# Two deformable convolutions and a window attention on one Trainium2 core: where the layers' weights are split and what a stage clears and loads first

## The chip, the cores and the metric

The kernel runs on one core of one Trainium2 chip. The metric is the time of one execution on the device in microseconds (us), the median of several runs. Engines are named as in the profile: PE is TensorE's matmul, PEld its weight load, DVE is VectorE, ACT is ScalarE, POOL is GpSimd, SP is SyncE, whose queue issues all transfers of this kernel. Lines (L389) are those of the kernel before.

## The reference

The input has 8 images of 256 channels and 28 x 28 pixels. Two modulated deformable convolutions of 3 x 3 taps follow each other, 256 to 1024 channels with a ReLU, then 1024 to 256; a layer of normalisations and window attention comes behind them, which the change does not touch. One deformable convolution is, cut to its core:

```python
offset = conv2d(x, w_p, b_p)                    # 18 channels: where each tap reads
m = sigmoid(conv2d(x, w_m, b_m))                # 9 channels: a weight for each tap
p = offset + p0 + pn                            # positions, bilinear weights g_* from their fractions
x_off = (g_lt * gather(q_lt) + g_rb * gather(q_rb) + g_lb * gather(q_lb) + g_rt * gather(q_rt)) * m
y = einsum('bchwn,ocn->bohw', x_off, w_c)       # w_c: 3 x 3 x channels in x channels out
```

## The kernel before

The program is five stages in a row, each a function of its own with a barrier of all engines behind it: `stage_norm` (normalisation, and the offsets of layer 1), `stage_layer1`, `stage_offsets2` (the offsets of layer 2), `stage_layer2`, `stage_attention`. Within a stage each engine has its own program, written out in order; semaphores order the engines among each other, and nothing is scheduled by a tool. When a stage begins, POOL raises each of the stage's semaphores once, one after the other, ahead of a second barrier.

Matmuls run in f16. To keep f32's precision, each f32 operand is split into a high half (f16) and a low half (what the first left over), and `three_passes` multiplies high by high, low by high and high by low. Operands are scaled by a power of two taken from their largest element, which DVE finds over the free dimension and POOL over the partitions (`partition_all_reduce`).

The weights of a layer are 18 slots of 128 x 1024 words. `Weights.load` brings them in as f32, two slots further on than their halves will stand (`W_LAG`), so the split can run in place: ACT writes the high half of slot c (`split_high`, L378 to L384), DVE the low half (`split_low`, L386 to L390), and ACT may be two slots ahead of DVE, no more. Semaphores `s_whi` and `s_wlo` count the slots. `stage_norm` splits layer 1's weights as its last step (L551, L578); `stage_offsets2` splits layer 2's (L1207, L1233) ahead of the offsets of the last image, which both engines have still to do.

The gather of a deformable convolution is a matmul, too: `Sampler` builds matrices of bilinear weights. `Sampler.load` spreads one block's positions over 112 partitions by two transfers (columns with masks `cm`, L678 and L683, and rows `row`, L680 and L685). For each block, ACT takes |column - q| (`dcol`, L714), DVE makes the hat function and multiplies the mask in (L743, L746); for each pair of a target and a source block, ACT takes |row - q| (L718), DVE multiplies both (`g`, L752), ACT writes the high half (L731) and DVE the low half (L765). Where all offsets are small, which a flag in SBUF says (`both_bands`, each engine reads it at a layer's start, L778), only neighbouring blocks are paired; this branch is the one that runs.

`stage_layer1` samples first and multiplies by the weights after (L1088 to L1096). Its SP loads the first image (`xt_of(0)`), then the positions. `stage_layer2` does it the other way round. For each image it goes through 7 units, one for each block of four rows, and in each through 5 steps of two taps (`YC`): PE multiplies the split block `hh` by the weights of the step (`products`, L1467 to L1481; step j uses slots 4 j to 4 j + 3, the last step two), ACT and DVE evict that as high and low halves `ys` (L1389, L1435), and PE samples it (`sample`). PE is one step ahead with `products`. In ACT's and DVE's programs the next unit's block of h (L1377, L1412) and its sampling matrices stand between the evictions.

`stage_offsets2` convolves the padded h, held as `hp` for two images in turn, with the offset weights `wo`. At its start POOL clears `wo` (L1172), takes the largest element of h (L1173), later clears the first image of `hp` (L1177); DVE clears the second image (L1183), makes the scale of h, and prepares the offset weights (`offset_weights_dve`, L399 to L419), of which ACT makes the high half (L431). SP loads the grid `p0n`, the bias, the offset weights `wo32`, then h in 56 blocks through three slots. Each block is split into the inside of `hp` by ACT (L1226) and DVE (L1196), 8 operations each; the clears give it its border of zeros. PE starts on an image when its 7 blocks are split.

## Time and profile before

| | |
|---|---|
| median of 3 runs | 4806.17 us (4805.86 to 4807.49) |
| the profiled execution | 4804.91 us, its span on the chip 4803.1 us |
| busy in the span: PE, PEld, DVE, ACT, POOL | 88%, 68%, 55%, 42%, 3% |
| PE's mean granted clock | 0.958 of full speed |
| transfers | 383.21 MB, 80 GB/s over the span |

The profiled execution's own time is 1.8 us over its span and 1.3 us below the median. The stages' first and last instructions give their stretches in the span: `stage_norm` to about 149 us, `stage_layer1` to 1690, `stage_offsets2` to 1964, `stage_layer2` to about 3650, the attention after that. Busy shares over the span mix stages with different limits, so they are read by stretch; the start of a row of the timeline is in us from the span's start, its second number is the busy time in us of the instructions that it merges, and brackets hold the idle time of the engine just before and what ended it.

### The profile page before, as it was taken

How to read it: one execution, taken by the hardware profiler on the slowest of the kernel's cores; microseconds unless marked ns; L12 is line 12 of the kernel's file. 1: busy time of each engine (PE TensorE's matmuls, PEld its weight loads, DVE VectorE, ACT ScalarE, POOL GpSimd, SP SyncE). 2: the span in 40 equal slices, each digit the busy share in tenths (PEclk: the TensorE clock that was granted, in tenths of full speed). 3: DMA queues.
4: the chain of work that ended last, by engine and by line, in shares of the span. 5: the costliest groups of instructions: out<-in, count | busy, mean ns of one | idle time of the engine just before them, and what ended most of it. 6: DMA issues, size and time to landing. Idle time of an engine off the chain costs nothing. (4 is left out here: it accounts for less than half of the span.)

```text
span 4803.1 us, 102555 instructions
## 1 busy us (share of the span) xinstructions
PE 4225.1 (88%) x44616; PEld 3256.9 (68%) x44616; DVE 2650.9 (55%) x3851; ACT 2038.2 (42%) x3298; POOL 166.7 (3%) x116
## 2 busy tenths in 40 slices
PE   5599999999999949699999999999995777777776
PEld 3398998988988935476666767666673555555554
DVE  7635435444444258544444443544444888888886
ACT  4534434334334247433333333333333655555553
POOL 0000000000000000000000000000000011101111
PEclk9799999999999979899999999999997999999998
DMA  5222222322222154312122131221212332333232
GB/s 195 76 71 74 84 57 77 89 63 77 69 66 76 36 185 129 96 50 86 44 80 83 38 105 46 90 64 57 90 31 77 90 85 69 86 87 92 78 89 54
DMA packets 158556, 383.21 MB, mean 80 GB/s; under 512 B 37798, under 2 KB 100758, under 8 KB 153932
## 3 DMA queue, kind: packets, MB, share of 16 engines
q1 hardware_dynamic: 158092, 376.50, 26.3%
q8 instruction: 355, 5.82, 0.5%
q14 instruction: 109, 0.89, 0.1%
HBM read 290.39 MB, written 66.18 MB: 74 GB/s over the span
## 5 line engine op out<-in xcount | busy, mean ns | idle before, releaser
L141 PE MATMUL m_ps_y<-weights,m_hh 128*112 128x512 f16 (+1 forms) x6720 | 1355.3, 358 | 41.5 <-DVE m_hh L1412 41.5
L141 PE MATMUL l_ps_h<-l_xo,weights 128*128 128x224 f16 (+1 forms) x13824 | 1197.3, 246 | 0.6 <-ACT l_h L989 0.6
L141 PEld LDWEIGHTS l_ps_h<-l_xo,weights 128*128 128x128 f16 x13824 | 1163.3, 96 | 34.8 <-issue 0.9
L141 PEld LDWEIGHTS m_ps_y<-weights,m_hh 128*112 128x112 f16 x6720 | 838.4, 130 | 473.9 <-DVE m_hh L1412 44.7
L1435 DVE TENSOR_TENSOR m_y<-m_ps_y,m_y 112x512 f16<-112x512 f32 x280 | 177.6, 637 | 712.2 <-ACT m_y L1389 712.2
L2181 PE MATMUL a_acc<-a_sm,a_v 112*64 112x392 f16 (+7 forms) x6720 | 478.6, 283 | 30.1 <-ACT a_raw L2022 29.5
L1389 ACT ACTIVATE m_y<-m_ps_y 112x512 f16<-112x512 f32 x280 | 154.2, 551 | 824.6 <-PE m_ps_y L141 824.6
L2037 ACT ACTIVATE a_sm<-a_ring 112x784 f16<-112x784 f32 (+3 forms) x448 | 310.7, 695 | 324.5 <-PE a_ring L2158 167.7
L1882 DVE TENSOR_TENSOR a_sm<-a_sm,a_mask 112x1008 f16<-112x1008 f16 (+10 forms) x672 | 417.0, 659 | 0.0
L1871 DVE SCALAR_TENSOR_TENSOR a_sm<-a_ring,a_sm 112x784 f16<-112x784 f32 (+3 forms) x448 | 359.0, 802 | 104.0 <-ACT a_sm L2037 102.1
L2181 PEld LDWEIGHTS a_acc<-a_sm,a_v 112*64 112x64 f16 x6720 | 318.6, 114 | 142.0 <-issue 38.0
L141 PE MATMUL l_ps_x<-l_gh,l_xt 112*128 112x504 f16 (+2 forms) x2400 | 359.2, 303 | 58.9 <-DVE l_gh L765 47.9
L141 PE MATMUL m_ps_o<-m_gh,m_y 112*128 112x280 f16 (+6 forms) x3888 | 377.3, 248 | 8.7 <-DVE m_y L1435 8.7
L2150 PE MATMUL a_ring<-a_stacks 128*64 128x392 f16 (+13 forms) x1792 | 224.6, 320 | 165.8 <-DVE a_sm L1871 156.6
L141 PEld LDWEIGHTS m_ps_o<-m_gh,m_y 112*128 112x128 f16 x3888 | 311.9, 97 | 78.9 <-DVE m_gh L765 12.1
L989 ACT ACTIVATE l_h<-l_ps_h,scale_w 128x224 f32<-128x224 f32 (+1 forms) x256 | 104.6, 419 | 586.1 <-PE l_ps_h L141 585.1
L141 PEld LDWEIGHTS l_ps_x<-l_gh,l_xt 112*128 112x128 f16 x2400 | 190.9, 98 | 184.6 <-issue 54.8
L765 DVE SCALAR_TENSOR_TENSOR m_gh<-m_g,m_gh 112x1008 f16<-112x1008 f32 x152 | 183.7, 1208 | 159.8 <-ACT m_gh L731 159.4
L765 DVE SCALAR_TENSOR_TENSOR l_gh<-l_g,l_gh 112x1008 f16<-112x1008 f32 x152 | 183.1, 1208 | 157.2 <-ACT l_gh L731 156.8
L731 ACT ACTIVATE l_gh<-l_g 112x1008 f16<-112x1008 f32 x152 | 158.6, 1043 | 260.2 <-DVE l_g L752 259.7
L731 ACT ACTIVATE m_gh<-m_g 112x1008 f16<-112x1008 f32 x152 | 158.4, 1042 | 234.2 <-DVE m_g L752 234.2
L2150 PEld LDWEIGHTS a_ring<-a_stacks 128*64 128x64 f16 (+1 forms) x1792 | 92.8, 111 | 241.9 <-DVE a_sm L1871 189.9
(172 smaller groups left out, 3851.7 us busy)
## 6 DMA issues: line engine op xcount, KB each, us to landing
l_cm<-pos_d SPq DMA_DIRECT2D x56, 882.0 KB, 6.5
m_cm<-pos_d SPq DMA_DIRECT2D x56, 882.0 KB, 6.0
h_d<-l_h SPq DMA_DIRECT2D x56, 448.0 KB, 3.2
o_h<-h_d SPq DMA_DIRECT2D x56, 448.0 KB, 3.4
m_h<-h_d SPq DMA_DIRECT2D x56, 448.0 KB, 3.5
l_row<-pos_d SPq DMA_DIRECT2D x56, 441.0 KB, 8.0
m_row<-pos_d SPq DMA_DIRECT2D x56, 441.0 KB, 6.7
q_d<-a_qh SPq DMA_DIRECT2D x16, 1176.0 KB, 5.1
```

The source lines that it names most:

```text
L141: mm = pe.matmul(out, lhs(a), rhs(b), start=start and i == 0, stop=stop and i == 2, skip_group_check=True)
L731: act.activation(out, shape(self.g[:, n % 3, :]), ACT.Relu).then_inc(k.s_ghi, 1)
L765: dve.scalar_tensor_tensor(lo, shape(self.g[:, n % 3, :]), 0.0, hi, ALU.max, ALU.subtract).then_inc(k.s_glo, 1)
L989: act.activation(hb[:, at:at + n, m, :], ps_h[:, m % 4, 0:n * BP].rearrange("p (r q) -> p r q", q=BP), ACT.Relu, scale=kept.scale_of("w1") ...
L1389: act.activation(ys[:, y % YS, 0, 0:nt * C], ps_y[:, y % YS, 0:nt * C], ACT.Copy).then_inc(k.s_yhi, 1)
L1435: dve.tensor_tensor(ys[:, y % YS, 1, 0:nt * C], ps_y[:, y % YS, 0:nt * C], ys[:, y % YS, 0, 0:nt * C], ALU.subtract).then_inc(k.s_ylo, 1)
L1871: dve.scalar_tensor_tensor(sm[:, slot(b, u), 2:4, 0:m], of_heads(u), 0.0, sm[:, slot(b, u), 0:2, 0:m], ALU.max, ALU.subtract).then_inc(k.s ...
L1882: dve.tensor_tensor(sm[:, slot(b, u), :, to:to + m], sm[:, slot(b, u), :, of:of + m], mask[:, at:at + m].unsqueeze(1).broadcast_to([BP, 4, ...
L2037: act.activation(sm[:, slot(b, u), 0:2, 0:width(0, u)], of_heads(u), ACT.Relu).then_inc(k.s_hi, 1)
L2150: mm = pe.matmul(bank[c:d, 0:m], stacks[:, 0, 2 * p + e, t * BP + c:t * BP + d], stacks[:, 1, 2 * p + e, row * S:row * S + m], start=True, ...
L2181: mm = pe.matmul(acc[64 * e:64 * (e + 1), w, into:into + m], v[:, t, 2 * p + e, of, :], sm[:, slot(b, u), 2 * half + e, at:at + m], start= ...
```

## The change

It has three parts.

In layer 1, the split of all 18 slots moves from the last step of `stage_norm` to the first of `stage_layer1`, on ACT and DVE, ahead of the reading of the flag; PE waits for all slots behind the sampling of the first two blocks. `stage_norm` now ends once the scale is there. SP issues the positions of the first block ahead of the first image.

In `stage_offsets2`, POOL takes the largest element of h first and clears only the 5 padding columns of `wo`; the clears of the two whole images of `hp` go, and DVE clears their borders instead, in eight operations behind the scale of h, counted by a new semaphore `s_edge` on which PE waits. The offset weights are loaded ahead of grid and bias. ACT splits the first block of h ahead of the offset weights.

In layer 2, the split leaves the end of `stage_offsets2` and moves into the first unit of the first image in `stage_layer2`, in the groups of slots that the five steps use: the first two groups ahead of the first sampling matrices, the others each behind an eviction. PE waits, in the first unit of an image, for the slots of each step; this is met at once from the second image on.

The hunks below touch, in this order, `Weights`, `stage_norm`, `stage_layer1` (SP, ACT, DVE, PE), `stage_offsets2` (SP, POOL, DVE, ACT, PE) and `stage_layer2` (ACT, then PE; DVE has the same calls with `split_low`).

```diff
-    def split_high(self, act, inv, k):
-        act.wait_ge(k.s_wscale, since(3))
-        for c in range(W_SLOTS):
+    def split_high(self, act, inv, k, begin, end):
+        for c in range(begin, end):
...
@@ -548,7 +547,7 @@
-            wts.split_low(dve, kept.inv_of("w1"), k)
+            dve.wait_ge(k.s_wscale, since(3))
...
-            wts.split_high(act, kept.inv_of("w1"), k)
...
@@ -933,8 +931,9 @@
+                smp.load(sp, 0, 0, pos_d)
                 xt_of(0)
-                done = 0
+                done = 1
...
+            wts.split_high(act, kept.inv_of("w1"), k, 0, W_SLOTS)
...
+            wts.split_low(dve, kept.inv_of("w1"), k, 0, W_SLOTS)
...
+                pe.wait_ge(k.s_wlo, since(W_SLOTS))
...
@@ -1143,17 +1146,20 @@
+        def edges(i):
+            all_ = hp[:, i].rearrange("p m h i j -> p (m h) i j")
+            return (all_[:, :, 0, :], all_[:, :, PADW - 1, :],
+                    all_[:, :, 1:PADW - 1, 0:1], all_[:, :, 1:PADW - 1, PADW - 1:PADW])
...
+            sp.dma_start(wo32[:], woff2).then_inc(k.s_wo, 16)
             sp.dma_start(p0n[:], consts["p0n"]).then_inc(k.s_const, 16)
             sp.dma_start(bo[:], boff2).then_inc(k.s_const, 16)
-            sp.dma_start(wo32[:], woff2).then_inc(k.s_wo, 16)
...
-            pool.memset(wo[:], 0.0).then_inc(k.s_zero, 1)
             pool.partition_all_reduce(kept.hmax[:, 1:2], kept.hmax[:, 0:1], 128, ABSMAX
                                       ).then_inc(k.s_hall, 1)
+            pool.memset(wo[:].rearrange("p h k o -> p (h k) o")[:, :, OFF:32], 0.0).then_inc(k.s_zero, 1)
             pool.memset(reach[:], 0.0).then_inc(k.s_zero, 1)
             offset_weights_pool(pool, maxes2, most2, k)
-            pool.memset(as_words(hp[:, 0]), 0.0).then_inc(k.s_zero, 1)
...
-            dve.memset(as_words(hp[:, 1]), 0.0).then_inc(k.s_zero, 1)
             dve.wait_ge(k.s_hall, since(1))
             power_of_two(dve, k.s_hscale, kept.hmax[:, 1:2], kept.scale_of("h"), kept.inv_of("h"))
+            for i in range(2):
+                for edge in edges(i):
+                    dve.memset(edge, 0.0).then_inc(k.s_edge, 1)
...
-            wts.split_low(dve, kept.inv_of("w2"), k)
+            dve.wait_ge(k.s_wscale, since(3))
             positions_dve(dve, B - 1, offs, p0n, pos, reach, k)
...
+            act.wait_ge(k.s_hscale, since(3))
+            high(0)
             offset_weights_act(act, wo32, wo, kept, k, "p2", "m2")
...
-            wts.split_high(act, kept.inv_of("w2"), k)
             offsets_act(act, B - 1, psB, osc[:, 1:2], bo, offs, msk, k)
...
             pe.wait_ge(k.s_wolo, since(2))
+            pe.wait_ge(k.s_edge, since(8))
...
@@ -1284,6 +1295,12 @@
+        PER_GROUP = 4096 // W_SLOT
+        def slots_of(j):
+            return PER_GROUP * j, min(W_SLOTS, PER_GROUP * (j + 1))
...
                     split(b, 0)
+                    for j in range(2) if first else ():
+                        wts.split_high(act, kept.inv_of("w2"), k, *slots_of(j))
                     smp.act(act, b, smp.plan.of_unit(0)[-1] + 1)
...
+                            if first and u == 0 and j + 2 < NY:
+                                wts.split_high(act, kept.inv_of("w2"), k, *slots_of(j + 2))
                             if ahead and j == 1:
                                 split(b, u + 1)
...
+                    if u == 0:
+                        pe.wait_ge(k.s_wlo, since(slots_of(j)[1]))
                     pe.wait_ge(k.s_ylo, since(earlier(b, y, YS, NY * U)))
```

How the instructions stand at three places follows; lines are those of the kernel that each fence belongs to, and `l_`, `o_` and `m_` ahead of a tile's name are layer 1, the second offset stage and layer 2. First ACT from the end of `stage_norm` into layer 1, before, up to the first |column - q|:

```order
L383 ACTIVATE weights<-weights,inv_w 128x1024 x18
L446 UNCONDITIONAL_BRANCH
L949 UNCONDITIONAL_BRANCH
L778 TENSOR_LOAD far
L778 ISA x2
L779 COMPARE_AND_BRANCH
L714 ACTIVATE l_dcol<-l_cm,negq_s 112x1008
```

And in the changed kernel:

```order
L445 UNCONDITIONAL_BRANCH
L948 UNCONDITIONAL_BRANCH
L382 ACTIVATE weights<-weights,inv_w 128x1024 x18
L776 TENSOR_LOAD far
L776 ISA x2
L777 COMPARE_AND_BRANCH
L712 ACTIVATE l_dcol<-l_cm,negq_s 112x1008
```

The 18 high halves, which stood ahead of the branch out of `stage_norm`, now stand behind the branch into layer 1 and ahead of the reading of the flag. Next DVE at the start of the second offset stage, before:

```order
L1183 MEMSET o_hp 128x7200
L129 TENSOR_SCALAR hmax<-hmax 128x1
L131 TENSOR_SCALAR scale_w<-hmax 128x1
L133 TENSOR_SCALAR inv_w<-scale_w 128x1
L403 TENSOR_REDUCE o_maxes<-o_wo 128x1 x2
L129 TENSOR_SCALAR o_most<-o_most 128x2
L131 TENSOR_SCALAR scale_w<-o_most 128x2
```

And in the changed kernel:

```order
L129 TENSOR_SCALAR hmax<-hmax 128x1
L131 TENSOR_SCALAR scale_w<-hmax 128x1
L133 TENSOR_SCALAR inv_w<-scale_w 128x1
L1192 MEMSET o_hp 128x16x15 x2
L1192 MEMSET o_hp 128x16x28 x2
L1192 MEMSET o_hp 128x16x15 x2
L1192 MEMSET o_hp 128x16x28 x2
L402 TENSOR_REDUCE o_maxes<-o_wo 128x1 x2
L129 TENSOR_SCALAR o_most<-o_most 128x2
L131 TENSOR_SCALAR scale_w<-o_most 128x2
L133 TENSOR_SCALAR inv_w<-scale_w 128x2
```

The clear of a whole image at the head is gone, and four rows of two border clears stand behind the scale of h, ahead of the largest offset weight. Last DVE at the start of layer 2, before (`m_hh` is the split block of h, `m_gh` the sampling matrices, `m_y` the evicted products):

```order
L1412 SCALAR_TENSOR_TENSOR m_hh<-m_h,inv_w,m_hh 128x896
L743 TENSOR_SCALAR m_dcol<-m_dcol 112x1008
L746 TENSOR_TENSOR m_col<-m_dcol,m_cm 112x1008
L752 SCALAR_TENSOR_TENSOR m_g<-m_drow,m_col 112x1008
L743 TENSOR_SCALAR m_dcol<-m_dcol 112x1008
L746 TENSOR_TENSOR m_col<-m_dcol,m_cm 112x1008
L752 SCALAR_TENSOR_TENSOR m_g<-m_drow,m_col 112x1008
L765 SCALAR_TENSOR_TENSOR m_gh<-m_g,m_gh 112x9x112 x2
L1435 TENSOR_TENSOR m_y<-m_ps_y,m_y 112x512 x2
L1412 SCALAR_TENSOR_TENSOR m_hh<-m_h,inv_w,m_hh 128x896
```

And in the changed kernel:

```order
L1434 SCALAR_TENSOR_TENSOR m_hh<-m_h,inv_w,m_hh 128x896
L388 SCALAR_TENSOR_TENSOR weights<-weights,inv_w 128x1024 x8
L741 TENSOR_SCALAR m_dcol<-m_dcol 112x1008
L744 TENSOR_TENSOR m_col<-m_dcol,m_cm 112x1008
L750 SCALAR_TENSOR_TENSOR m_g<-m_drow,m_col 112x1008
L741 TENSOR_SCALAR m_dcol<-m_dcol 112x1008
L744 TENSOR_TENSOR m_col<-m_dcol,m_cm 112x1008
L750 SCALAR_TENSOR_TENSOR m_g<-m_drow,m_col 112x1008
L763 SCALAR_TENSOR_TENSOR m_gh<-m_g,m_gh 112x9x112 x2
L1459 TENSOR_TENSOR m_y<-m_ps_y,m_y 112x512
L388 SCALAR_TENSOR_TENSOR weights<-weights,inv_w 128x1024 x4
L1459 TENSOR_TENSOR m_y<-m_ps_y,m_y 112x512
```

The 18 low halves, which stood in the stage ahead of this one, now stand in groups of 8 and 4 between the block of h, the sampling matrices and the evictions; the last 2 follow behind the third eviction.

## Rows read from the trace of the kernel before

**Rows 1.** Stretch of layer 2: us, PE, PEld, DVE, ACT, POOL busy, clock, DMA share.
```profile
2067.00:3650.00 1583.00, 1555.62 (x10087) 1083.54 (x10085) 689.42 (x767) 533.87 (x650) 0.00 (x0) 1.00 0.21 65
```

**Rows 2.** Timeline, stage 1's end to layer 1: start, us, engine, operation, [idle before].
```profile
124.82 0.15 DVE L133 TENSOR_SCALAR inv_w<-scale_w 128x1 int32<-128x1 int32 x1
...
126.26 22.49 DVE L389 SCALAR_TENSOR_TENSOR weights<-weights,inv_w 128x1024 f16<-128x1024 f32 x18 [1.28 <-ACT weights L383]
...
152.34 0.06 DVE L1003 MEMSET hmax<- 128x2 f32 x1 [3.59 <-PEq L312]
153.17 0.35 SPq L907 DMA_DIRECT2D l_xt<-xT_d  x1
...
161.32 1.13 ACT L714 ACTIVATE l_dcol<-l_cm,negq_s 112x1008 f32<-112x1008 f32 x1 [13.89 <-DMA l_cm<-pos_d]
162.49 0.68 DVE L743 TENSOR_SCALAR l_dcol<-l_dcol 112x1008 f32<-112x1008 f32 x1 [10.09 <-ACT l_dcol L714]
...
168.15 7.42 PE L141 MATMUL l_ps_x<-l_gh,l_xt 112*128 112x504 f16 x30 [47.87 <-DVE l_gh L765]
```

**Rows 3.** Timeline, start of the second offset stage.
```profile
1698.70 3.94 POOL L1172 MEMSET o_wo<- 128x4608 f16 x1 [1574.36 <-POOLq L312]
...
1700.28 6.06 DVE L1183 MEMSET o_hp<- 128x7200 f32 x1 [9.65 <-issue]
...
1706.77 2.24 DVE L403 TENSOR_REDUCE o_maxes<-o_wo 128x1 f32<-128x1296 f32 x2
...
1709.37 6.17 POOL L1177 MEMSET o_hp<- 128x7200 f32 x1
1709.54 6.02 DVE L129 TENSOR_SCALAR o_most<-o_most 128x2 f32<-128x2 f32 x1 [0.53 <-POOL o_most L424]
...
1716.07 2.20 ACT L431 ACTIVATE o_wo<-o_wo,inv_w 128x1296 f16<-128x1296 f32 x2 [26.82 <-DVE inv_w L133]
...
1718.17 6.78 ACT L1226 ACTIVATE o_hp<-o_h,inv_w 128x112 f16<-128x112 f32 x24
...
1738.05 18.98 PE L219 MATMUL o_psA<-o_hp,o_wo 128*32 128x392 f16 x376 [49.19 <-DVE o_hp L1196]
```

**Rows 4.** DMA issues: tile and source, queue, count, KB each, median us to landing.
```profile
o_wo<-in_woff SPq DMA_DIRECT2D x1, 972.0 KB, 5.2
```

**Rows 5.** Tile o_h, its 12 transfers from 1690 to 1745.
```profile
DMA to landing us min/median/max: 2.9/3.3/7.1
```

**Rows 6.** Timeline, end of the second offset stage.
```profile
1936.02 2.78 PE L263 MATMUL o_psB<-o_quarters,sel_s 128*27 128x392 f32 x4 [3.31 <-ACT o_msk L243]
...
1938.62 22.50 DVE L389 SCALAR_TENSOR_TENSOR weights<-weights,inv_w 128x1024 f16<-128x1024 f32 x18 [1.29 <-ACT weights L383]
...
1960.83 1.22 ACT L243 ACTIVATE o_msk<-o_psB,o_bo,o_osc 27x392 f32<-27x392 f32 x2
```

**Rows 7.** Timeline, start of layer 2, first unit.
```profile
1973.10 1.15 DVE L1412 SCALAR_TENSOR_TENSOR m_hh<-m_h,inv_w,m_hh 128x896 f16<-128x896 f32 x1 [5.37 <-ACT m_hh L1377]
...
1974.30 13.10 PE L141 MATMUL m_ps_y<-weights,m_hh 128*112 128x512 f16 x48 [35.50 <-DVE m_hh L1412]
...
1996.41 0.69 DVE L1435 TENSOR_TENSOR m_y<-m_ps_y,m_y 112x512 f16<-112x512 f32 x1 [2.15 <-ACT m_y L1389]
...
1997.43 1.21 DVE L752 SCALAR_TENSOR_TENSOR m_g<-m_drow,m_col 112x1008 f32<-112x1008 f32 x1 [0.33 <-ACT m_drow L718]
...
1999.81 1.21 DVE L765 SCALAR_TENSOR_TENSOR m_gh<-m_g,m_gh 112x1008 f16<-112x1008 f32 x1 [1.17 <-ACT m_gh L731]
...
2006.35 5.34 PE L141 MATMUL m_ps_y<-weights,m_hh 128*112 128x512 f16 x24
```

**Rows 8.** Groups of 1974 to 1990: names, form, xcount | busy, mean ns | idle.
```profile
L746 DVE TENSOR_TENSOR m_col<-m_dcol,m_cm 112x1008 f32<-112x1008 f32 x2 | 2.4, 1209 | 0.1
```

**Rows 9.** Busy time, granted clock and DMA share, first 5.2 us of layer 2.
```profile
1974.30:1979.50 5.20, 5.20 (x13) 2.68 (x14) 1.96 (x3) 2.27 (x2) 0.00 (x0) 0.50 1.03 260
```

**Rows 10.** Line 765 in layer 2: duration ns min/median/max, first and last start.
```profile
L765 DVE SCALAR_TENSOR_TENSOR m_gh<-m_g,m_gh x152: 1200/1209/1210, 1986.0 to 3598.8; 112x1008 f16<-112x1008 f32 x152
```

54 lines of the change are left out of this document (29 added, 25 removed).

## The prediction

> **What bounds the kernel now.** Read first the busy time by stretch: inside layer 2 TensorE is busy for 1555.62 of 1583 us at the full clock [rows 1], so there an engine beside it can only matter by making it wait. Then look at the timeline where TensorE does wait. Three waits stand out, each at the start of a stage, and they are named in the rows of its first matmuls: 47.87 us ahead of layer 1 [rows 2], 49.19 us ahead of the second offset stage [rows 3], 35.50 us ahead of layer 2 [rows 7]. Together 132.6 us of the 4803.1 us span. In these stretches the chain runs over DVE, ACT, barriers and transfers, one after the other, and what is taken out of them moves all that follows by the same amount. The chain of waits of the page reaches back only into the attention stage, so it can't be used here; the timeline takes its place.
>
> The change has three parts, one for each of these waits.
>
> **Part 1, weights of layer 1 and the first positions.** Before, the scale is there at 124.97 (124.82 + 0.15); ACT and DVE then split the 18 slots in turn, DVE's last ends at 126.26 + 22.49 = 148.75. The pair costs 148.75 - 124.97 = 23.8 us, 1.25 us a slot at DVE's pace. Then come the barrier and the new stage's semaphores (3.59 us idle, to 152.34), the reading of the flag (SP's first transfer is issued at 153.17), and the positions' transfer, for which ACT waits until 161.32; DVE's first operation on them starts at 162.49 [rows 2].
> After: the stage ends once the scale is there and the last image's positions are stored. From the scale to the next stage's first instruction I allow between 3.6 us (the gap of before) and 5.6 us, since the store may land after the scale; 4.7 us taken, so layer 1 starts at 129.7. The split runs there, 23.8 us, to 153.5; the transfers are issued at its start and need 161.32 - 152.34 = 9.0 us, so they hide wholly under the 23.8, and the order of the first two (positions ahead of the image) is worth nothing while the split covers both. After the split DVE reads the flag, about the 0.8 us that SP took from 152.34 to 153.17, 1.0 taken, so its first operation on positions starts at 154.4 instead of 162.49. **Gain 8.1 us**, bounds 6.7 (gap 5.6, flag 1.5) and 9.7 (gap 3.6, flag 0.5). Put shortly, the split stays on the path and 9 us of transfer leaves it. TensorE's new wait for the whole split is over long before the first product of weights, which stands behind the sampling of the first two blocks.
>
> **Part 2, start of the second offset stage.** Before, POOL clears the padded offset weights (3.94 us from 1698.70), DVE clears one image of 7200 words (6.06 us from 1700.28), then come the scale of h and the largest offset weight (2.24 us at 1706.77). At 1709.37 POOL starts to clear the other image, 6.17 us, and right beside it an operation of DVE on 128x2 words takes 6.02 us. Only then does ACT split the offset weights, at 1716.07 [rows 3].
> After: POOL's maximum comes first, so DVE is through with the scale of h, three short steps of 0.15 us as in rows 2, some 0.5 us after 1700.28. The eight border clears follow, 4 of 240 words and 4 columns of 448 elements, 2752 together. The row of 7200 words in 6.06 us gives 0.84 ns each, so 2.3 us, ending near 1703.1. They lie in the shadow of the weights' transfer, which is now first in its queue: issued at 1698.70 in place of the positions' grid, landing 5.2 us later [rows 4] at 1703.9. Without that cover they would cost their 2.3 us. Then 2.24 us for the maxima, 0.53 us for POOL's part, 0.15 us for the DVE step that took 6.02, and 0.51 us to ACT (1716.07 less 1709.54 + 6.02): 1707.3. ACT now has the first block of h ahead of that (8 of 24 operations in 6.78 us, 2.3 us [rows 3]). That block's transfer is still issued at about 1699.9 and lands between 2.9 and 7.1 us later [rows 5]; 5.6 taken, since it stands behind the weights. So ACT is free at 1705.5 + 2.3 = 1707.8, and this is what ends last. **Gain 1716.07 - 1707.8 = 8.3, of which I take 8.0 us**, bounds 5.9 (only the clash of 6.02 us goes) and 8.8 (the block lands early and 1707.3 ends last). From ACT's split to TensorE's first matmul at 1738.05 the chain is the old one, by transfers in three slots, and ACT's lead of one block meets the same third transfer.
>
> **Part 3, weights of layer 2.** At the end of the offset stage the split stood ahead of the last image's offsets: DVE 22.50 us from 1938.62, and ACT's last masks at 1960.83 + 1.22 = 1962.05. Without it the next thing late is TensorE's last sum, 1936.02 + 2.78 = 1938.80, then one offset pass (0.6, like one of the two mask passes) and both mask passes (1.22): 1940.6 [rows 6]. Stores, flag, barrier and the first load of h follow as before, so layer 2 reaches its first split block **21.4 us** sooner.
> Some of this is given back, since the split now stands on DVE between the samples of the first unit. On the clock of before, with h's first block ready at 1973.10 + 1.15 = 1974.25 [rows 7], DVE does: 8 slots at 1.25, to 1984.3; two sampling pairs of the first unit, 0.68 + 1.21 + 1.21 twice, then 1.21 twice [rows 2, 7, 8], to 1992.9; the first eviction 0.69, 4 slots 5.0, the second eviction 0.69, 4 slots 5.0, to 2004.3; the next block of h 1.15, a pair with ACT's turn between (1.21 + 1.17 + 1.21), an eviction 0.69, to 2009.8; 2 slots 2.5, a pair 3.6, an eviction 0.69, to 2016.6. TensorE has its slots for the five products at 1979.3, 1984.3, 1998.6, 2004.3 and 2012.3, and its work fits between (13.10 us for the first two, of which 5.2 us at half the clock [rows 7, 9], so some 5.3 us for each full one later), so DVE's eviction at 2016.6 ends last. With about 1 us of sampling behind it, the second unit's first product starts at 2017.5 against 2006.35 before: 11.1 us later. From there TensorE is busy throughout, as before. **Gain 21.4 - 11.1 = 10.3 us.** Bounds: -1.1 if nothing covers the split (22.5 in full), 16.4 if TensorE waits for the first four slots alone (5.0). The rows above give a value between, and it leans on nothing but DVE's order.
> What the split now meets on the way is transfers. The operation of DVE that is nearest to it in kind took 1200 to 1210 ns in all its 152 runs of layer 2 [rows 10], those in the busiest stretch of transfers (share 1.03 [rows 9]) among them, so I add nothing for it. The Trainium skill, "SBUF — State Buffer", section "SBUF: two separate sides", says the same as a rule: engines and transfers reach the memory by different ports and do not slow each other. By that rule the split's price beside transfers is what it was, and the rival below that adds to it falls away.
>
> **The sum.** 8.1 + 8.0 + 10.3 = 26.4 us; one semaphore more in all costs nothing that can be seen. The profiled execution took 4804.91 us (span 4803.1), 1.26 below the median of 4806.17. So 4804.91 - 26.4 = 4778.5 by the profile, and against the median 4806.17 - 26.4 = 4779.8; **4780** is the forecast.
>
> **Rivals.**
> The split of layer 2 covers worse: ACT and DVE, which hand slots to each other two at a time, also hand over evictions, and each waits for the other's turn. If each of the five steps of the first unit loses another 1.2 us, part 3 falls to 4 and the time is 4786. For it: the 1.17 us of waiting in rows 7. Against: ACT is two slots ahead. Chance 0.14.
> It covers better: TensorE's later steps lend DVE time, and only the first wait counts, part 3 is 16.4, time 4774. Against: the evictions stand in DVE's program behind the slots. Chance 0.09.
> The split beside transfers is half as slow again: +11.9 in layer 1 and about as much in layer 2, time 4803, no change that can be told. Rows 10 speak against it. The same would follow if the parts did not do what they say, for instance if layer 1 waited for code at its start and for the positions anyway. Chance 0.05.
> Slower than before: TensorE's clock. Layer 2's first 5.2 us run at 0.50 of the clock [rows 9], the 1.2 GHz level, after the idle time of 35.50 us. The change cuts the first unit's stream into five pieces with waits between. If the engine stayed at 1.2 GHz for all of that and beyond, each 2 us of such time would lose one, and the 26.4 us would be used up after 53 us at the low level; from the point where it lasts longer than 58 us instead of 5.2, the kernel is slower than before, 4806 and up (4809 at 64 us). The Trainium skill, "TensorE: Matmul & The Clock Gate", section "HAM oscillation — how this bites in real kernels", describes such a case, short groups of matmuls that start slow again after every wait; here the groups have five waits in all, and DVE's order, not TensorE, ends last in that stretch. Chance 0.03.
>
> **How the numbers follow.** The forecast with all its bounds has 0.69, the rivals 0.14, 0.09, 0.05, 0.03. 4780 is the time of the likeliest. The range takes the bounds of parts 1 and 2 and both covers of part 3: 4806.2 - (9.7 + 8.8 + 16.4) = 4771.3 below, 4806.2 - (6.7 + 5.9 + 4) = 4789.6 above; 4772 to 4789 leaves out the two last rivals and the far corners. A measurement of this kernel can tell about 0.2%, 9.6 us, from no change, so "faster" is below 4796.6: all but the last two, 0.92. Same 0.05, slower 0.03.
>
> **What would show it.** Right, if in the new profile layer 1's first |column| operation starts with no wait for its transfer, right behind the split, and TensorE's wait ahead of layer 1 is near 40 us; if DVE's 128x2 operation is back at 0.15 us and TensorE's wait ahead of the offset stage is near 41 us; if in layer 2 TensorE's first product starts after four slots some 19 us after its last sum, and has waits of a few us in the first unit, on DVE. Wrong, if the border clears are longer than the weights' transfer, if the slots take more than 1.25 us beside transfers, or if the granted clock of layer 2's first 60 us stays low.

## The result and the profile after

| | before | after |
|---|---|---|
| median of 5 runs | 4805.86 us (4804.15 to 4807.49) | 4783.06 us (4781.38 to 4786.77) |
| the profiled execution, its span | 4804.91, 4803.1 us | 4786.77, 4785.0 us |

The ratio is 0.9954, with a 95% interval of 0.9940 to 0.9969: 22.8 us faster, and the interval's upper end lies beyond the 0.2% that can be told from no change. 4780 was forecast, in a range of 4772 to 4789. The profiled execution of after is the slowest of its five, 3.7 us over their median, which matters below.

The three places, in the timeline of the changed kernel (start, us, engine, operation, [idle before <- releaser]). First the end of stage 1 and the start of layer 1, to set against [rows 2]:

```profile
129.50 0.06 DVE L1004 MEMSET hmax<- 128x2 f32 x1 [4.55 <-PEq L312]
130.41 0.33 SPq L676 DMA_DIRECT2D l_cm<-pos_d  x1
130.69 22.49 DVE L388 SCALAR_TENSOR_TENSOR weights<-weights,inv_w 128x1024 f16<-128x1024 f32 x18 [1.14 <-ACT weights L382]
...
151.77 1.12 ACT L712 ACTIVATE l_dcol<-l_cm,negq_s 112x1008 f32<-112x1008 f32 x1
...
153.10 0.68 DVE L741 TENSOR_SCALAR l_dcol<-l_dcol 112x1008 f32<-112x1008 f32 x1
...
158.75 1.84 PE L141 MATMUL l_ps_x<-l_gh,l_xt 112*128 112x504 f16 x4 [38.53 <-DVE l_gh L763]
```

The split takes 22.49 us for 18 slots, as before, though the transfers now run beside it. ACT's first operation on positions has no wait for them (13.89 us before), and DVE's first one starts at 153.10 for 162.49. TensorE's wait is 38.53 for 47.87 us.

Then the start of the second offset stage, to set against [rows 3]:

```profile
1688.91 0.35 SPq L1160 DMA_DIRECT2D o_wo<-in_woff  x1
1688.95 0.36 POOL L1178 PARTITION_ALL_REDUCE hmax<-hmax  x1 [1564.64 <-POOLq L312]
1689.18 0.79 POOL L1180 MEMSET o_wo<- 128x720 f16 x1
...
1689.35 0.15 DVE L129 TENSOR_SCALAR hmax<-hmax 128x1 f32<-128x1 f32 x1 [8.38 <-POOL hmax L1178]
...
1689.99 0.52 DVE L1192 MEMSET o_hp<- 128x240 uint32 x2
...
1692.02 0.43 DVE L1192 MEMSET o_hp<- 128x448 f16 x1 [1.52 <-issue]
1693.96 0.92 DVE L1192 MEMSET o_hp<- 128x448 f16 x3 [1.51 <-DMA o_wo<-in_woff]
...
1698.36 0.43 DVE L1192 MEMSET o_hp<- 128x448 f16 x1 [1.52 <-issue]
1698.42 2.18 DVE L402 TENSOR_REDUCE o_maxes<-o_wo 128x1 f32<-128x1296 f32 x2
...
1701.13 0.17 DVE L129 TENSOR_SCALAR o_most<-o_most 128x2 f32<-128x2 f32 x1 [0.53 <-POOL o_most L423]
...
1701.80 2.20 ACT L430 ACTIVATE o_wo<-o_wo,inv_w 128x1296 f16<-128x1296 f32 x2 [3.39 <-DVE inv_w L133]
...
1723.71 0.85 PE L219 MATMUL o_psA<-o_hp,o_wo 128*32 128x392 f16 x8 [44.52 <-DVE o_hp L1203]
```

The eight clears (L1192) are busy for 2.7 us, but they run from 1689.99 to 1698.79, 8.8 us: ahead of each column of 448 elements DVE idles 1.52 us, "issue" as releaser. (The row that names the weights' transfer has the same idle time as the other three; that transfer happened to land 0.1 us ahead of its start.) The transfer of the offset weights landed at 1693.84, and the maxima began at 1698.42, 4.6 us later, behind the clears. Not all of that is the clears': the maxima wait for the grid and the bias, too, which now land behind the weights (below). From the stage's first instruction to the first convolution are 34.80 us, for 39.35 before (1738.05 - 1698.70).

Last the end of that stage and the start of layer 2, to set against [rows 6, 7]:

```profile
1924.70 2.36 PE L263 MATMUL o_psB<-o_quarters,sel_s 128*27 128x392 f32 x4 [3.31 <-ACT o_msk L243]
...
1939.88 1.15 DVE L1434 SCALAR_TENSOR_TENSOR m_hh<-m_h,inv_w,m_hh 128x896 f16<-128x896 f32 x1 [5.12 <-ACT m_hh L1394]
...
1946.03 12.02 PE L141 MATMUL m_ps_y<-weights,m_hh 128*112 128x512 f16 x48 [18.97 <-DVE weights L388]
...
1960.17 4.97 DVE L388 SCALAR_TENSOR_TENSOR weights<-weights,inv_w 128x1024 f16<-128x1024 f32 x4
...
1960.40 1.31 PE L141 MATMUL m_ps_o<-m_gh,m_y 112*128 112x224 f16 x12 [2.35 <-DVE m_y L1459]
...
1965.19 7.51 PE L141 MATMUL m_ps_y<-weights,m_hh 128*112 128x512 f16 x24 [3.48 <-DVE weights L388]
...
1973.62 5.35 PE L141 MATMUL m_ps_y<-weights,m_hh 128*112 128x512 f16 x24
...
1983.31 5.34 PE L141 MATMUL m_ps_y<-weights,m_hh 128*112 128x512 f16 x24
```

The last sum starts at 1924.70 and the second unit's first product at 1983.31, 58.61 us later; before it was 70.33 us (1936.02 to 2006.35). The waits in the first unit are 18.97, 2.35 and 3.48 us, on DVE, and then none.

**The ledger of this trace.** Layer 1 starts 9.4 us sooner, the offset stage's first convolution adds 4.55, layer 2's start 11.7: 25.7 us. Layer 1 itself takes 0.4 us less (the offset stage starts at 1688.91 for 1698.70), and between the offset stage's first convolution and last sum 3.0 us are lost (200.99 for 197.97 us), so 23.0 us are left at layer 2's second unit. From there to the end of layer 2 both take the same time, to 0.1 us. The attention, which no edit touches, took 4.9 us longer in this execution, which leaves the spans' 18.1.

### The profile page after: what moved, and what is told of

It is laid out like the page before. It is cut to its first block and busy times, and to the rows that moved or that the text cites. A ratio compares the mean times of both kernels' runs of the same rounds, so it can differ in the third digit from the quotient of the medians.

```text
span 4785.0 us, 102597 instructions
## 1 busy us (share of the span) xinstructions
PE 4231.1 (88%) x44616; PEld 3260.2 (68%) x44616; DVE 2639.3 (55%) x3858; ACT 2037.2 (43%) x3298; POOL 154.3 (3%) x115
## 3 DMA queue, kind: packets, MB, share of 16 engines
q1 hardware_dynamic: 158092, 376.50, 26.4%
```

## The experiments

**The parts one by one.** Each kernel is the one before with one part of the change, so its diff is that part's hunks above. The first:

```diff
 def stage_norm
-            wts.split_low(dve, kept.inv_of("w1"), k)
+            dve.wait_ge(k.s_wscale, since(3))
...
 def stage_layer1
...
+                smp.load(sp, 0, 0, pos_d)
                 xt_of(0)
...
+            wts.split_high(act, kept.inv_of("w1"), k, 0, W_SLOTS)
...
+            wts.split_low(dve, kept.inv_of("w1"), k, 0, W_SLOTS)
```

> The kernel before with the first part alone: layer 1's weights are split inside layer 1, positions are loaded ahead of the first image's blocks; the second offset stage and layer 2 are as before. Theory: the parts simply add up, and what layer 1's first matmul gains in the trace of the whole change (158.75 us for 168.15 us, 9.4 us) reaches the end: 9.4 to 9.7 us under before, some 4796.3 us; the last value of layer 1 comes 9.4 to 9.7 us sooner. Rival: the stages behind give part of it back (TensorE's clock meets them at another phase), as the whole change's offset stage gave back 3 us of its 14.3: 5 to 8 us under before. My forecast for this part was 8.1 us (6.7 to 9.7).

Measured 4794.19 us for 4804.35 before on the same chip, ratio 0.9980 (0.9971 to 0.9990): 10.2 us under.

The second part alone, whose clears and order are those of the change, while the split of layer 2's weights stays at the stage's end:

```diff
 def stage_offsets2
+            for i in range(2):
+                for edge in edges(i):
+                    dve.memset(edge, 0.0).then_inc(k.s_edge, 1)
...
+            high(0)
             offset_weights_act(act, wo32, wo, kept, k, "p2", "m2")
```

> The kernel before with the second part alone: the start of the second offset stage (offset weights loaded first, borders alone cleared, by VectorE behind the scale, first block's half ahead of the weights); both splits as before. Theory: as in the trace of the whole change, the eight border clears end 8.9 us after they begin instead of 2.3 us, the offset weights' maxima wait for them, and the first convolution comes 4.5 us sooner; that reaches the end: 4.5 us under before, 4801.3 us. Rival: the 3 us that the whole change's offset stage lost between its first convolution and its last sum belong to this part (the weights' transfer then stands differently to the blocks): 1.5 us under before, 4804.3 us. My forecast for this part was 8.0 us (5.9 to 8.8).

Measured 4800.02 for 4804.35 us, ratio 0.9990 (0.9981 to 0.9999): 4.3 us under. Its clears again have 1.52 us ahead of every column; from the stage's first instruction to the first convolution are 34.68 us, for 34.80 in the whole change.

The third part alone:

```diff
 def stage_offsets2
-            wts.split_low(dve, kept.inv_of("w2"), k)
+            dve.wait_ge(k.s_wscale, since(3))
...
 def stage_layer2
...
+                    for j in range(2) if first else ():
+                        wts.split_low(dve, kept.inv_of("w2"), k, *slots_of(j))
...
+                            if first and u == 0 and j + 2 < NY:
+                                wts.split_low(dve, kept.inv_of("w2"), k, *slots_of(j + 2))
```

> The kernel before with the third part alone: layer 2's weights split inside layer 2, two groups ahead of the first product and one behind each of the next three; the rest as before. Theory: the parts add up; the trace of the whole change gives this part 23.0 - 11.3 = 11.7 us (unit 1's product against the last sum): 11.7 us under before, 4794.1 us. Rival: part of that is the last convolution's cold clock in the whole change's profiled run (20.18 us for 18.54 us), whose loss was counted ahead of the part: then it is 10.3 us as forecast or less, down to 8 us. Forecast: 10.3 us (-1.1 to 16.4).

Measured 4793.09 for 4804.35 us, ratio 0.9979 (0.9969 to 0.9988): 11.3 us under. From its last sum (1934.07) to the second unit's first product (1992.89) are 58.82 us, for 70.33 before. So the three parts are worth 10.2, 4.3 and 11.3 us, 25.8 together, close to the 25.7 of the ledger; the whole change's 22.8 differs from that sum by less than the parts' intervals, some 4 us each to either side. The second part's interval, up to 0.9999, barely leaves out no change; its place in the trace carries it.

**What holds the offset weights.** The clears moved to GpSimd, where nothing seems to wait for them:

```diff
             offset_weights_pool(pool, maxes2, most2, k)
+            for i in range(2):
+                for edge in edges(i):
+                    pool.memset(edge, 0.0).then_inc(k.s_edge, 1)
...
-            for i in range(2):
-                for edge in edges(i):
-                    dve.memset(edge, 0.0).then_inc(k.s_edge, 1)
```

> The changed kernel with the eight border clears taken from VectorE to GpSimd, behind GpSimd's maximum of the offset weights; nothing else. Theory: VectorE's border clears are what holds the offset weights' maxima (the weights landed at 1693.9 us, the maxima began at 1698.4 us). Off VectorE, the maxima begin at the landing, 4.5 us sooner; ScalarE then meets its first block's half (until 1698.4 us), so that the first convolution comes some 3.4 us sooner: 4779.7 us. Rival 1: the wait between the clears is VectorE idling for something else (the weights' landing itself): 0, 4783 us. Rival 2: GpSimd clears borders so slowly that TensorE waits for them (eight clears over 21 us in all): slower than the changed kernel by what is over.

Measured 4785.96 us, ratio to before 0.9963 (0.9949 to 0.9976): no gain over the changed kernel. Its timeline shows half of the theory confirmed, and a cost that neither theory had:

```profile
1694.31 2.24 DVE L402 TENSOR_REDUCE o_maxes<-o_wo 128x1 f32<-128x1296 f32 x2 [4.80 <-DMA o_bo<-in_boff]
...
1696.91 9.69 POOL L1185 MEMSET o_hp<- 128x480 f16 x8
1697.08 9.55 DVE L129 TENSOR_SCALAR o_most<-o_most 128x2 f32<-128x2 f32 x1 [0.53 <-POOL o_most L423]
...
1707.13 2.20 ACT L430 ACTIVATE o_wo<-o_wo,inv_w 128x1296 f16<-128x1296 f32 x2 [8.66 <-DVE inv_w L133]
```

The maxima now start when the transfers are there, 5.8 us behind the stage's start for 9.5 in the changed kernel. That is 3.7 us sooner and not 4.5, as the bias lands last: the weights were there 0.8 us earlier. But right behind the maxima DVE's operation on 128x2 words takes 9.55 us, until the last of GpSimd's eight clears is done: the clash of 6.02 us that the kernel before had at the same operation [rows 3], and that the change had removed, is back and longer. The first convolution comes 40.45 us after the stage's start, 1.1 later than before the change. Two rows of the changed kernel show where it does not come: the same line on 128x1 words took 0.15 us at 1689.35 beside another clear by GpSimd, of 0.79 us, and on 128x2 words with GpSimd idle 0.17. The Trainium skill, "SBUF — State Buffer", section "Who interferes with whom", gives a rule of this kind: GpSimd and VectorE's two-port forms of a single-source operation share a pair of ports as an exclusive lock, and the later one stands still until the first is done. These rows agree with it, but here the operation stood still for all eight clears in a row, not for one instruction; that 128x2 takes the two-port form and 128x1 doesn't was not measured apart.

**Which clears cost.** VectorE keeps the clears, but a column is cleared in 32-bit words:

```diff
+            words = hp[:, i].rearrange("p m h i j -> p (m h i j)").bitcast(F32).rearrange(
+                "p (n i j) -> p n i j", i=PADW, j=PADW // 2)
             return (all_[:, :, 0, :], all_[:, :, PADW - 1, :],
-                    all_[:, :, 1:PADW - 1, 0:1], all_[:, :, 1:PADW - 1, PADW - 1:PADW])
+                    words[:, :, 1:PADW - 1, 0:1], words[:, :, 1:PADW - 1, PADW // 2 - 1:PADW // 2])
...
+            act.wait_ge(k.s_edge, since(8))
             high(0)
```

> The changed kernel with the four border columns cleared as 32-bit words (448 words each, the inner neighbour with them) in place of 448 single 16-bit elements; ScalarE's first half waits for the clears, since it then writes the inner neighbour. VectorE keeps the clears. Theory A: the 1.5 us of idle time ahead of every column clear belong to stores of single 16-bit elements; as words a column takes some 0.5 us, all eight clears 3 us, they end ahead of the weights' landing, the maxima begin at that landing (4.5 us sooner than in the changed kernel) and the first convolution comes 3.4 us sooner: 4779.7 us. Theory B: they belong to any store that jumps a row per element; then the eight clears take 8.9 us again, and the first convolution stays where it is: 4783 us.

Measured 4778.55 us, ratio 0.9944 (0.9931 to 0.9958): 4.5 us under the changed kernel, which the two intervals don't tell apart, so the trace has to decide:

```profile
1688.82 0.52 DVE L1194 MEMSET o_hp<- 128x240 uint32 x2
...
1689.67 0.43 DVE L1194 MEMSET o_hp<- 128x448 f32 x1 [0.33 <-issue]
1690.41 0.92 DVE L1194 MEMSET o_hp<- 128x448 f32 x3 [0.32 <-issue]
...
1692.41 0.43 DVE L1194 MEMSET o_hp<- 128x448 f32 x1 [0.32 <-issue]
1693.04 2.24 DVE L402 TENSOR_REDUCE o_maxes<-o_wo 128x1 f32<-128x1296 f32 x2 [0.20 <-DMA o_bo<-in_boff]
...
1697.08 2.18 ACT L430 ACTIVATE o_wo<-o_wo,inv_w 128x1296 f16<-128x1296 f32 x2
...
1718.83 7.49 PE L219 MATMUL o_psA<-o_hp,o_wo 128*32 128x392 f16 x134 [40.89 <-DVE o_hp L1205]
```

Theory A holds: 448 stores again, one to a row, now of a whole word, with 0.33 us ahead of each operation for 1.52. The clears take 4.0 us, the transfers cover them (the maxima wait another 0.20 us for the bias), and the stage's start to the first convolution is 31.09 us (1718.83 - 1687.74, where its weights' transfer was issued), 3.7 us less than in the changed kernel. Against before that is 8.3 us, which is what the prediction had for a covered clear, and as it had said, ACT goes from the first block of h to the offset weights without a wait.

Whether it is the half-filled word or the jump from row to row was asked with pairs:

```diff
-                    all_[:, :, 1:PADW - 1, 0:1], all_[:, :, 1:PADW - 1, PADW - 1:PADW])
+            pairs = hp[:, i].rearrange("p m h i j -> p (m h) (i j)")[
+                :, :, PADW - 1:PADW - 1 + (PADW - 1) * PADW].rearrange("p n (i j) -> p n i j", j=PADW)
+            return all_[:, :, 0, :], all_[:, :, PADW - 1, :], pairs[:, :, :, 0:2]
...
+                for n, edge in enumerate(edges(i)):
+                    if n == 2:
+                        dve.wait_ge(k.s_edge, since(3 * i + 2))
...
```

> The changed kernel with the two border columns of an image cleared in one go as 16-bit pairs (the right border of a row and the left of the next lie side by side: 464 pairs, 928 elements). VectorE waits for the two rows ahead of each. Theory A: the idle time ahead of a column clear comes from every 16-bit store that fills half of a 32-bit word, of which a pair that straddles two words has two: the same 3.1 us of idle time per image as the two columns had, clears 8.5 to 9 us in all, first convolution unmoved: 4783 us. Theory B: it comes per jump from row to row: 464 jumps cost 1.6 us per image, the clears end about 2.5 us sooner and the first convolution comes 2.4 us sooner: 4780.7 us.

```profile
1688.86 0.51 DVE L1195 MEMSET o_hp<- 128x240 uint32 x2
...
1691.14 1.32 DVE L1195 MEMSET o_hp<- 128x928 f16 x3 [1.76 <-issue]
...
1694.22 0.83 DVE L1195 MEMSET o_hp<- 128x928 f16 x1 [1.76 <-issue]
1694.83 2.17 DVE L402 TENSOR_REDUCE o_maxes<-o_wo 128x1 f32<-128x1296 f32 x2
```

The idle time is 1.76 us for 464 pairs (with a wait for the rows in it). Had it gone with the half-filled words, the pairs would have had 3.1, so theory A is out and theory B fits; but 448 jumps with a 32-bit word had a fifth of the idle time, so the width counts, too. Whether it grows with the jumps is not shown: both 16-bit forms have about 450 of them, and a fixed time for each such operation would look the same. The first convolution comes 32.27 us after the stage's start. The time, 4781.4 us (ratio 0.9958, 0.9942 to 0.9973), can't be told from the changed kernel's. What the engine does in that time no row shows.

**The order in layer 1.** The image's blocks ahead of the positions again:

```diff
-                smp.load(sp, 0, 0, pos_d)
                 xt_of(0)
+                smp.load(sp, 0, 0, pos_d)
```

> The changed kernel with layer 1's first transfers in the old order (the image's blocks, then the positions). Theory: the order earns nothing, since VectorE splits weights until 153.1 us and the positions are wanted only then, while they landed at 136.1 us: 0, 4783 us, layer 1's first matmul again near 158.8 us. Rival: behind the blocks the positions land after 153 us, and the first matmul comes later by what is over, up to 5 us: 4788 us.

Measured 4782.97 us, ratio 0.9957 (0.9942 to 0.9972); TensorE's wait is 38.41 us for 38.53, the positions landed at 139.2 us for 136.1, long ahead of their use. The order is worth nothing that shows, as the prediction said.

**The order in layer 2.** All 18 slots ahead of the first samples (ACT's calls are changed alike):

```diff
-                    for j in range(2) if first else ():
-                        wts.split_low(dve, kept.inv_of("w2"), k, *slots_of(j))
+                    if first:
+                        wts.split_low(dve, kept.inv_of("w2"), k, 0, W_SLOTS)
...
-                            if first and u == 0 and j + 2 < NY:
-                                wts.split_low(dve, kept.inv_of("w2"), k, *slots_of(j + 2))
```

> The changed kernel with all 18 slots of layer 2's weights split ahead of the first product, inside layer 2, and none behind the products. Theory: what the third part earns comes from the order in layer 2, the split lying beside the first products. Then the first product begins 18 x 1.25 us after 1940.95 us, at 1963.5 us, unit 1's product 32 us later as in the kernel before, at 1995.5 us for 1983.3 us: 12 us slower than the changed kernel, 4795 us. Rival: VectorE's total work (evictions and split) bounds the start wherever the split stands, or only moving it over the stage's boundary pays: within 4 us of the changed kernel, 4783 to 4787 us.

```profile
1945.72 12.62 PE L141 MATMUL m_ps_y<-weights,m_hh 128*112 128x512 f16 x48 [19.07 <-DVE weights L388]
...
1972.87 2.40 PE L141 MATMUL m_ps_o<-m_gh,m_y 112*128 112x224 f16 x12 [14.53 <-DVE m_y L1457]
...
1992.10 5.34 PE L141 MATMUL m_ps_y<-weights,m_hh 128*112 128x512 f16 x24
```

Measured 4792.48 us, ratio 0.9973 (0.9962 to 0.9984), 9.4 us over the changed kernel. The expected time, 4795, came near, but the expectation had the place wrong: the first product waits only for its own four slots, as in the changed kernel, and the loss is the next wait, 14.53 us on an eviction that stands behind the split in DVE's program. From the last sum (1923.86) to the second unit's first product are 68.24 us, against 58.61 spread and 70.33 before. So of the third part's gain 9.6 us come from the spread, and 2.1 from moving over the stage's boundary alone.

**Two groups early.** In the offset stage DVE and ACT idle beside the last convolution, if the scale of the weights is worked out ahead of the last positions but one:

```diff
 def stage_offsets2
-            positions_dve(dve, B - 2, offs, p0n, pos, reach, k)
             wts.largest_of_parts(dve, maxes, k, PARTS)
             dve.wait_ge(k.s_wmax, since(PARTS + 2))
             power_of_two(dve, k.s_wscale, most[:], kept.scale_of("w2"), kept.inv_of("w2"))
-            dve.wait_ge(k.s_wscale, since(3))
+            wts.split_low(dve, kept.inv_of("w2"), k, 0, EARLY)
+            positions_dve(dve, B - 2, offs, p0n, pos, reach, k)
...
+                if b == B:
+                    act.wait_ge(k.s_wscale, since(3))
+                    wts.split_high(act, kept.inv_of("w2"), k, 0, EARLY)
...
```

> The changed kernel with the first two of layer 2's five weight groups (8 of 18 slots) split in the offset stage beside TensorE's last convolution, where VectorE and ScalarE idle (the scale is worked out ahead of the last but one positions for it); the other groups behind the first products as before. Theory: in the changed kernel layer 2's start is bounded by VectorE's split: its first product waits 18.97 us, the second 2.35 us, the third 3.48 us for weights. With 10 us of the split gone from there, the first product begins behind the first block's own split, 4.9 us sooner, and the two waits shrink to under 1 us together: unit 1's product 8 to 10.7 us sooner, 4772 to 4775 us. Rival 1: TensorE's low clock bounds these products, so that only the first 4.9 us or less are gained: 4778 us. Rival 2: the split holds up ScalarE's copy of the last convolution's quarters, and the last sum comes later by what is over: 4783 us or more.

```profile
1898.32 18.54 PE L219 MATMUL o_psA<-o_hp,o_wo 128*32 128x392 f16 x432 [2.90 <-DVE o_hp L1206]
...
1905.71 10.00 DVE L388 SCALAR_TENSOR_TENSOR weights<-weights,inv_w 128x1024 f16<-128x1024 f32 x8 [1.29 <-ACT weights L382]
...
1921.47 2.78 PE L263 MATMUL o_psB<-o_quarters,sel_s 128*27 128x392 f32 x4 [3.31 <-ACT o_msk L243]
...
1938.30 12.13 PE L141 MATMUL m_ps_y<-weights,m_hh 128*112 128x512 f16 x48 [14.04 <-DVE m_hh L1438]
...
1956.96 7.85 PE L141 MATMUL m_ps_y<-weights,m_hh 128*112 128x512 f16 x24 [3.49 <-DVE weights L388]
...
1975.42 5.34 PE L141 MATMUL m_ps_y<-weights,m_hh 128*112 128x512 f16 x24
```

Measured 4772.92 us, ratio 0.9933 (0.9920 to 0.9947), 10.1 us under the changed kernel. The 8 slots lie wholly beside the last convolution, and layer 2's first product waits for the first block of h alone. From the last sum to the second unit 53.95 us, 4.7 less. The expectation's other half fell: the third group's wait stays, 3.49 us, since its slots still stand behind the first eviction, and so the trace gives no more than rival 1 had, though not for its reason. The time lies in the expected range all the same, so that was not by the mechanism expected. The other 5 us stand in the trace where nothing was edited: this execution has 198.2 us between the offset stage's first convolution and last sum and 1166.0 in the attention, near the low ends of what the traces have there (below), and the changed kernel's first trace is near the high ends. But all five runs of this kernel (4768.6 to 4774.9) lie below all of the changed kernel's (4779.6 and up), so these 5 us are not mere spread of one execution, and their cause is open.

**Both, and three groups early.** The first kernel has the two edits above together, the columns as words and the early groups:

```diff
+                    words[:, :, 1:PADW - 1, 0:1], words[:, :, 1:PADW - 1, PADW // 2 - 1:PADW // 2])
...
+EARLY = 8
...
+            wts.split_low(dve, kept.inv_of("w2"), k, 0, EARLY)
```

> The changed kernel with both gains that the runs so far point to: border columns cleared as 32-bit words, and the first two weight groups of layer 2 split beside the last convolution. Theory: they lie at different places and add up: 4.5 us (words against the changed kernel) and 10.1 us (early groups against it) under 4783.1 us, so 4768.5 us; first convolution 3.4 us sooner from the end of layer 1 than in the changed kernel, no wait for weights ahead of layer 2's first product. Rival: the offset stage gives the first gain back, since the weights' transfer sets when the third image's blocks land: 4773 us, as with the early groups alone.

Measured 4771.15 us for 4802.36 before on the same chip, ratio 0.9932 (0.9919 to 0.9946). The time doesn't show the gains add up: two groups early alone had 0.9933. Its first convolution does come sooner after the end of layer 1, by 3.8 us (38.96 for 42.75 in the changed kernel), and the rival is not seen: from there to the last sum are 198.11 us, for 198.23 with the early groups alone. In this trace the gain is hidden by an offset stage that starts 1.9 us later (1690.28 for 1688.43) and by 0.8 us more from the last sum to the second unit.

The second has one group more early, and the later ones moved up by one step:

```diff
-EARLY = 8
+EARLY = 12
...
-                            if first and u == 0 and j + 2 < NY:
-                                wts.split_low(dve, kept.inv_of("w2"), k, *slots_of(j + 2), EARLY)
+                            if first and u == 0 and j + 3 < NY:
+                                wts.split_low(dve, kept.inv_of("w2"), k, *slots_of(j + 3), EARLY)
```

> As the kernel with both gains, but three groups (12 of 18 slots) split beside the last convolution, which is 20 us long. Theory: the remaining wait for weights in layer 2's start (3.5 us, third group) goes; 12 slots of 1.25 us from about 1906 us on end near 1921 us, 1 us behind the last convolution, and ScalarE's copy of its quarters comes that much later: 2 to 2.5 us under the kernel with two groups early. Rival: the copy of the quarters comes later by more than the wait was worth, as the split starts later than I think: slower than two groups early by 1 us or more.

```profile
1895.98 20.18 PE L219 MATMUL o_psA<-o_hp,o_wo 128*32 128x392 f16 x432 [3.07 <-DVE o_hp L1208]
...
1903.37 15.00 DVE L388 SCALAR_TENSOR_TENSOR weights<-weights,inv_w 128x1024 f16<-128x1024 f32 x12 [1.29 <-ACT weights L382]
...
1952.64 5.35 PE L141 MATMUL m_ps_y<-weights,m_hh 128*112 128x512 f16 x24
...
1969.42 5.34 PE L141 MATMUL m_ps_y<-weights,m_hh 128*112 128x512 f16 x24
```

Measured 4769.07 us, ratio 0.9930 (0.9916 to 0.9943), all five runs (4767.5 to 4772.2) below all of the changed kernel's on that chip (4779.6 to 4783.9). DVE's half of the split ended at 1918.4 and ACT's at 1917.05, 0.5 us ahead of ACT's copy of the convolution's result (`quarters`), which waited for TensorE and not for the split; the wait for the third group is gone, and the last sum to the second unit is 48.63 us, 5.3 less than with two groups alone. It has the lowest median of this study, 0.7% under the kernel before; the 2.1 us between it and the kernel with both gains and two groups are less than the runs tell apart.

**The changed kernel again,** without an edit.

> The changed kernel once more, unaltered, for the comparisons on this chip. Theory: 4783 us again, and the stretch from the first convolution to the last sum of the offset stage, 201.8 us in the first trace of the changed kernel and 199.2 us before, lies anywhere between 198 and 203 us, as in the other runs, whatever was edited: the 3 us that the first trace lost there are spread between runs. Rival: the stretch is 201.8 us again, and the loss belongs to the change.

Measured 4781.71 us, ratio 0.9955 (0.9942 to 0.9969). From its first convolution to its last sum are 197.14 us (1723.74 to 1920.88), for 200.99 in the first trace of the same kernel. The kernel with the first part alone, whose offset stage is the old one, had 201.30. So the rival is out, and the 3 us are spread between executions. (The expectation's 201.8 and 199.2 us are counted to about 1 us later.) The last convolution of the first trace shows one of its forms: 20.18 us at a granted clock of 0.92, for 18.53 us at 1.00 in the second trace of the same kernel.

## Why the prediction was right, and where it was not

**Part 1, forecast 8.1, in the trace 9.4, alone 10.2.** The step was right: the split stays on the path, and the transfers leave it. The missed size is the 1.0 us for the flag behind the split: the trace shows no time for it, |column| starts straight behind the split on both engines. The gap from the scale to the next stage was 4.56 us for the 4.7 allowed. 9.4 is near the upper bound of 9.7, which had the flag at 0.5.

**Part 2, forecast 8.0, in the trace 4.55, alone 4.3: this is the step that failed.** The prediction priced the border clears at 2752 elements of 0.84 ns, 2.3 us, and hid them under the weights' transfer. They took 8.8 us, and the transfer 4.9. The price came from a contiguous row of 7200 words and was applied to stores of one element to a row. That row may have had its own sign against it, not counted in: 1.58 us between the stage's start (1698.70) and the clear's (1700.28), put down to "issue" [rows 3]; no run shows that they belong to the clear. With the clears made cheaper by 32-bit words and covered, 8.3 us come, so the rest of the chain stood: the clash of 6.02 us went (0.17 us now), the transfer first in its queue. The prediction's own list had this as what would show it wrong, "if the border clears are longer than the weights' transfer"; the bound of 5.9 did not reach to it, since it was made with the clears at nothing.

**Part 3, forecast 21.4 - 11.1 = 10.3, in the trace 11.7, alone 11.3.** From the last sum to the first split block of h, 21.9 us sooner (38.23 to 16.33); given back 10.2 (32.10 to 42.28 from that block to the second unit). DVE's order gave the third product 24.3 us behind the block, and it came at 24.2. That DVE's fourth eviction ends last holds only just: in this trace TensorE has no wait behind the third product and its own work ends last, in the second trace of the same kernel its last sampling waits 0.24 us for that eviction. The rival of a cover that is worse is out, the better cover too.

**The clock.** In the windows of the first unit (us, five engines' busy time, granted clock, transfers' share and GB/s):

```profile
1946.03:1958.05 12.02, 12.02 (x48) 6.74 (x48) 11.72 (x11) 9.21 (x9) 0.00 (x0) 0.87 0.59 181
1960.40:1965.19 4.79, 1.31 (x12) 1.05 (x12) 4.77 (x5) 4.23 (x5) 0.00 (x0) 0.74 1.00 328
1965.19:1972.70 7.51, 7.51 (x26) 4.19 (x27) 7.49 (x7) 5.45 (x6) 0.00 (x0) 0.71 0.08 28
1972.70:1983.31 10.61, 10.61 (x86) 8.50 (x84) 8.24 (x10) 8.21 (x9) 0.00 (x0) 1.00 0.14 43
```

Behind the waits of 2.35 and 3.48 us TensorE runs partly at the 1.2 GHz level again (0.71 granted), and the third product takes 7.51 us for 5.35: the mechanism of the rival exists, at 2.2 us here. In all nine traces whose third product waits 3.5 us for its weights it takes 6.8 to 8.0 us; where three groups are split early there is no such wait, and the product takes 5.35. From 1972.70 on, ahead of the second unit, the clock is at 1.00, so the loss stays far from the 26.4 us that the rival needed. The rule of the Trainium skill that the prediction named for it, "TensorE: Matmul & The Clock Gate", section "HAM oscillation — how this bites in real kernels", agrees in kind with the row of 7.51 us.

**The split beside transfers.** Four slots took 4.97 us while the transfers' share was 1.00, as much as anywhere: that rival is out. The rule that engines and transfers do not slow each other ("SBUF — State Buffer", section "SBUF: two separate sides", the Trainium skill) agrees with these rows.

**The total.** 26.4 us were forecast, and the three places of the ledger gave 25.7: two parts were too low by 1.3 and 1.4 us and one too high by 3.5. That these errors nearly cancel is luck. The measured 22.8 lies lower for reasons outside the three places. Between the offset stage's first convolution and last sum the traces have 197.1 to 201.3 us, and the changed kernel alone 200.99 and 197.14, so that is spread. In the attention behind layer 2 they have 1165.6 to 1172.6 us. There both traces of the changed kernel are long, 1172.6 and 1171.2, where the kernel before has 1167.7, its single parts 1165.6 to 1167.7 and the kernels with early groups 1166.0 to 1168.6. One or two traces of a kernel can't tell whether these 3 to 5 us are spread or come with the change, in code that it doesn't touch; the cause is open.

## What to carry to other kernels

A step that is said to be hidden must be priced for its own form, not by the nearest row of another: a clear of single 16-bit elements, one to a row, took 4.3 ns an element here (1.94 us for 448), of contiguous words 1.1. And idle time that a profile calls "issue" ahead of an operation can belong to that operation's price, as it did here. Work that must come before a stage is cheapest beside a long stretch of another engine's, here the last convolution; within the stage, it should be cut to what each step needs, and ahead of nothing that other steps wait for.

## What the runs showed of the hardware that was not expected

- VectorE idles ahead of a strided clear, by 1.52 us for 448 single 16-bit elements, 1.76 for 464 pairs of them (with a wait in it) and 0.33 for 448 32-bit words, while 240 contiguous words (two operations in 0.52 us) have none.
- An operation of VectorE on 128x2 words stood still for 9.55 us beside eight clears by GpSimd, to the end of the last; one on 128x1 words beside a clear took 0.15 us.
- Behind waits of 2.35 and 3.48 us TensorE's next 24 matmuls took 7.51 us for 5.35, at a granted clock of 0.71.
